# Gather stage of a graph network: two TensorE drains a group in place of semaphore increments on the matmuls

**Profiler page.** How to read it: one execution, slowest core, us unless ns; L and a number is a source line. 1 busy time by engine, 2 the same in 40 slices (tenths; PEclk the granted TensorE clock), 3 DMA queues, 4 the chain that set the end, 5 groups by cost and what they waited for, 6 DMA issues and landing times.

```text
span 5457.3 us, 80203 instructions
## 1 busy us (share of the span) xinstructions
PE 4527.7 (83%) x15181; PEld 2054.8 (38%) x15182; DVE 1866.1 (34%) x7130; ACT 1187.8 (22%) x2852; POOL 3397.3 (62%) x3641
## 2 busy tenths in 40 slices
PE   5578888888888888868888888888888877599999
PEld 4322222222222222232222222223222225488888
DVE  8422222222222222242222222222222238677776
ACT  6201111111111101140111111111111127555555
POOL 0377777777777777647777777777777754411111
PEclk5676666666676666676667666666766668799999
DMA  4743333333333333353333333333333333411111
GB/s 116 224 134 105 105 105 105 105 105 105 105 105 105 105 104 105 89 155 105 105 105 105 105 105 105 105 105 105 105 105 104 105 96 106 149 48 50 48 50 45
DMA packets 261871, 565.11 MB, mean 104 GB/s; under 512 B 67263, under 2 KB 136225, under 8 KB 261794
## 3 DMA queue, kind: packets, MB, share of 16 engines
q0 software_dynamic: 171264, 466.66, 29.4%
q1 hardware_dynamic: 89522, 95.68, 6.2%
q10 hardware_dynamic: 1008, 1.92, 0.1%
HBM read 503.66 MB, written 60.36 MB: 103 GB/s over the span
## 4 chain that ended last, share of the span: by engine, by line
issue 34%; PE 27%; DMA 21%; POOL 10%; DVE 4%; POOLq 1%; ACT 1%; SPq 0%; DVEq 0%; ACTq 0%
DMA ring<-messages,idx_stage 20%; POOL ring L645 10%; PE ps L1703 8%; PE ps L1909 8%; PE ps L1924 4%; PE ps L1724 3%; PE ps L1601 2%; PE ps L1629 1%; POOLq L51 1%; DMA rows_mem<-in_x_dram 1%; ACT acc L825 1%; DVE dinvT L1342 0%; PE ps L1828 0%; DVE dinvT L1333 0%; POOLq L653 0%
## 5 line engine op out<-in xcount | busy, mean ns | idle before, releaser
L645 POOL DMA_INDIRECT ring<-messages,idx_stage x3328 | 3151.0, 947 | 1177.0 <-issue 791.0
L1703 PE MATMUL ps<-ring,onehot_mem 128*64 128x256 f32 x6656 | 2956.5, 553 | 683.3 <-DMA ring<-messages,idx_stage 618.7
L1703 PEld LDWEIGHTS ps<-ring,onehot_mem 128*64 128x64 f32 x6656 | 860.7, 177 | 2411.2 <-DMA ring<-messages,idx_stage 2111.5
L1172 DVE TENSOR_TENSOR acc<-acc,ps 128x128 f32 x832 | 239.8, 288 | 3130.2 <-PE ps L1601 3125.0
L779 ACT ACTIVATE win_rows<-ps 64x256 f32<-64x256 f32 x832 | 313.7, 377 | 1871.3 <-PE ps L1703 1864.7
L1161 DVE TENSOR_SCALAR onehot_mem<-iota_bf,tables 128x64 f32<-128x64 bf16 x3344 | 631.8, 268 | 100.9 <-issue 54.0
L704 POOL DMA_INDIRECT out_dram<-acc x128 | 128.3, 1002 | 587.9 <-DVE acc L1551 406.2
L768 ACT ACTIVATE idx_stage<-tables 128x8 int32 (+1 forms) x420 | 87.4, 209 | 1860.4 <-PE ps L1703 1860.0
L1909 PE MATMUL ps<-acc 128*128 128x256 f32 x2048 | 466.2, 380 | 0.8 <-ACT acc L955 0.8
L1909 PEld LDWEIGHTS ps<-acc 128*128 128x128 f32 x2048 | 384.3, 190 | 53.8 <-issue 1.2
L1601 PEld LDWEIGHTS ps<-ident,win_rows 64*128 64x128 f32 x1664 | 210.6, 177 | 504.9 <-issue 504.9
(11 more groups left out here) (264 smaller groups left out, 2036.7 us busy)
## 6 DMA issues: line engine op xcount, KB each, us to landing
ring<-messages,idx_stage POOLq DMA_INDIRECT x3328, 2.7
rows_mem<-in_x_dram SPq DMA_DIRECT2D x54, 448.0 KB, 4.1
acc<-routed_rows SPq DMA_DIRECT2D x64, 268.0 KB, 3.0
messages<-dinvT SPq DMA_DIRECT2D x23, 448.0 KB, 5.9
dinvT<-in_x_dram SPq DMA_DIRECT2D x22, 448.0 KB, 4.1
messages<-ring SPq DMA_DIRECT2D x19, 448.0 KB, 4.0
dinvT<-dinv_row SPq DMA_DIRECT2D x28, 224.0 KB, 3.4
messages<-rows_mem SPq DMA_DIRECT2D x14, 448.0 KB, 3.9
```

The costliest lines, as they stand in the source:

```text
L645: pool.indirect_dma_start(out=slots[:, s, :], out_offset=None, in_=t_dram[layer], in_offset=bass.IndirectOffsetOnAxis(ap=idx_stage[:, u, s ...
L1172: dve.tensor_tensor(sums(w, WIN), sums(w, WIN), ps[:, 2 + u, 0:KH * WIN].rearrange("p (k w) -> p k w", k=KH), ALU.add).then_inc(ev_fast, 1)
L1703: pe.matmul(ps[0:WIN, u, 0:D], onehot[:, u, j, 0:WIN], slots[:, s, :], start=j == 0, stop=j == CPG - 1).then_inc(chunks_used, 1)
```

**Starting point.**

| what | value |
| --- | --- |
| time, median of 3 | 5460.5 us (5457.96 to 5460.89) |
| the profiled execution's own time | 5459.0 us |
| its span | 5457.3 us |
| its granted TensorE clock, mean | 0.714 |
| PE busy | 4527.7 us (83%) |
| POOL (GpSimd) busy | 3397.3 us (62%) |
| DVE (VectorE) busy | 1866.1 us (34%) |
| ACT (ScalarE) busy | 1187.8 us (22%) |

**Reference program.**

```python
def gcn_conv(x, W, b, src, dst, n_nodes):
    ...
    xw = x @ W
    msg = xw[s] * norm[:, None]
    out = jax.ops.segment_sum(msg, d, num_segments=n_nodes)
    return out + b
...
out = gcn_conv(x, W1, b1, src, dst, N_NODES)
out = jax.nn.relu(batch_norm(out, gamma1, beta1))
out = gcn_conv(out, W2, b2, src, dst, N_NODES)
...
```

**Modification.** In the fast path, the four products of a group carry no increment any more; a drain behind them adds four to `chunks_used` at once. The two transposes of a window carry none either; a drain behind them adds one to `win_turned`. The waits of all readers are as before.

```diff
@@ turn_window
                     for k in range(KH):
-                        last = turn(ps[:, 2 + u, k * WIN:(k + 1) * WIN], win_rows[:, u, k * P:(k + 1) * P])
-                    last.then_inc(win_turned, 1)
+                        turn(ps[:, 2 + u, k * WIN:(k + 1) * WIN], win_rows[:, u, k * P:(k + 1) * P])
+                    pe.drain().then_inc(win_turned, 1)
@@ fast
                         pe.matmul(ps[0:WIN, u, 0:D], onehot[:, u, j, 0:WIN], slots[:, s, :],
-                                  start=j == 0, stop=j == CPG - 1).then_inc(chunks_used, 1)
+                                  start=j == 0, stop=j == CPG - 1)
+                    pe.drain().then_inc(chunks_used, CPG)
                     if not isinstance(g, int) or g > 0:
                         turn_window(g - 1, 1 - u)
```

**After the run.** Slower: a run takes 0.53% more time than it did.

| what | before | after |
| --- | --- | --- |
| time, median of 8 runs each | 5460.0 us | 5488.3 us |
| ratio, 95% interval | | 1.0053 (1.0042 to 1.0064) |
| span of the profiled execution | 5457.3 us | 5489.4 us |
| first to last gather, layer 1 | 2081.3 us | 2095.1 us |
| first to last gather, layer 2 | 2081.6 us | 2095.6 us |

The change made the kernel 28.3 us slower (0.53%). The two traces differ by 32.1 us: 27.7 us between the first and the last gather of the two layers, 1.4 us ahead of the first gather, 0.5 us between the layers and 2.5 us behind the last gather. It grew by 29.2 us, which is enough for the two stages.

The account below looks back on a forecast made before the run. The prediction took GpSimd's gathers, one every 1.25 us, to pace the gather stage (4160 of 5457 us). Stalls of 0.1 to 0.2 us at about 104 linear parts add 10 to 20 us: 5475 us, range 5457 to 5585.

Parts of the forecast that it names:

- GpSimd sets the pace, one gather in 1.25 us: Gather stage: GpSimd's 3328 gathers, 947 ns busy and 0.30 us idle each, take 4160 us of the 5457 us.
- In quiet groups the common free leaves about 2 us, behind a linear part it does not: Eight-place ring: a group's first gather needs all of the group two before; about 2 us remain, except behind linear parts.
- A drain costs 0.2 us, both 0.4 to 0.5 us a group: TensorE, around the transposes: a drain forbids both overlaps with products and adds array latency, estimated at 0.2 us each.
- In the example read from the trace, 0.6 us are left between the end of the products behind a linear part and the wait of the gather that needs their places: Products end at 2106.13, the gather starts at 2107.06, waiting some 0.3 us earlier; drains take about 0.5 of 0.6 us.
- TensorE's work just fits the 5.0 us of a group at 1.2 GHz: TensorE in each group: about 4.6 us of work in 5.0 us, so it stays about on pace with hardly any slack.
- the 0.3 us each from which the prediction expected TensorE to set the pace: Upward case: drains of 0.3 us would make TensorE the pace, adding 0.1 to 0.2 us on 832 groups.
- A stall of 0.1 to 0.2 us at each of about 104 parts, 10 to 20 us in all: GpSimd behind TensorE's linear parts: 0.1 to 0.2 us of stall at each of about 104, so 10 to 20 us.
- If a drain costs under 0.1 us, the slack holds everywhere and the time stays at 5461 us: Other side of the forecast: with drains under 0.1 us, GpSimd keeps 1.25 us a gather and time stays at 5461 us.
- late frees: Ring of eight places: places once free as soon as their chunk is used now wait for the whole group's products.
- The removed increments are on no path: Increments taken off the products and transposes: the prediction said they are on no path and gave no size.

**Why the prediction was right, and which term was too small.**

The main cause of the measured 28.3 us (0.53%) is that GpSimd, which paces the gather stage, has to wait for places of the ring behind TensorE's linear parts, the shares of the linear layer that TensorE does between two groups. Its stalls, the idle time before its gathers beyond the usual 0.30 us, went from 0.4 to 29.6 us. Of these, 22.5 us stand before the first gather of the second group behind a linear part, and each of these gathers starts 0.79 to 0.80 us after the end of the products whose places it waited for. Neither half of the change does this alone: with a common free by the last product and no drains the kernel took 9.1 us more than before, with both drains and a free at each of the first three products 6.6 us more.

- **GpSimd sets the pace, one gather in 1.25 us.** Right. Its gathers kept their 947 ns, and from the first to the last gather of both layers the time grew by 27.7 us, close to the 29.2 us by which the stalls grew.
- **In quiet groups the common free leaves about 2 us, behind a linear part it does not.** Right in kind. In the trace of before, the middle one of the other groups' first gathers came 2.38 us behind the products two groups earlier; of that 1.6 us are slack, by the 0.78 us told below. With half of each linear part left out, and all else as in the change, the stalls behind the parts fell from 22.5 to 3.2 us and the time was 7.1 us over before instead of 28.3 us.
- **A drain costs 0.2 us, both 0.4 to 0.5 us a group.** This term was too small by about half. At one place of each trace where TensorE was not kept waiting and had the full clock, a group's products and the next group's started 2.13 us apart before, 2.61 us with the drain behind the products, 2.53 us with the one behind the transposes and 2.99 us with both: 0.48, 0.40 and 0.86 us. At the low clock both cost 0.7 us a group. The drain behind the transposes also puts 0.45 us between them and a linear part, where there was none. With the frees late, this drain alone cost 25.4 us and the other alone 13.7 us.
- **In the example read from the trace, 0.6 us are left between the end of the products behind a linear part and the wait of the gather that needs their places.** Wrong: 0.15 us were left. The gather came 0.93 us behind the end of the products, and the prediction took off only its usual idle time of 0.3 us. But a gather that waits starts no sooner than 0.78 us behind the end: so do all 5 that stalled there with the common free and no drains, and with drains it is 0.79 to 0.80 us. That the forecast came near all the same is in part luck, since the example was a tight one: over the 98 places that can be compared, the gather came 1.82 us behind the end of the products in the middle case before the change, with 1.0 us to spare.
- **TensorE's work just fits the 5.0 us of a group at 1.2 GHz.** Wrong: with 4.6 us of work and 0.7 us of drains it does not. The drains were also longer than the 0.3 us each from which the prediction expected TensorE to set the pace, at 0.1 to 0.2 us on each of 832 groups, and yet it did not: the granted clock rose, from 0.67 to 0.76 on the mean of the stretch from 400 to 2200 us, and GpSimd kept 1.25 us a gather between its stalls.
- **A stall of 0.1 to 0.2 us at each of about 104 parts, 10 to 20 us in all.** Right in its place, too small in its sum, and spread otherwise: 34 stalls of 0.66 us on the mean. Some parts meet TensorE with slack and cost nothing; at the six places with two parts in a row they reached 2.1 us. A further 7.1 us of stalls, outside this term, were not foreseen.
- **If a drain costs under 0.1 us, the slack holds everywhere and the time stays at 5461 us.** Wrong: with no drain at all the late frees already cost 9.1 us, so even free drains would not have kept the time.
- **The removed increments are on no path.** No trace shows a gain from leaving them out: the gathers of both kernels follow at 1.25 us, and no closer. No run took them out alone.

The time, 5488.3 us, lay in the predicted range of 5457 to 5585 us and on the side that was given the chance of 0.54, slower by more than 0.2%; the step in time was 28.3 us, against 14.5 us forecast.

The Trainium skill, "TensorE: Matmul & The Clock Gate", in "Step-by-step: what each phase is for", says that the last column of a matmul still needs about 128 cycles through the array, and that this overlaps the start of the next matmul in a stream. By that page a drain would lay bare about 53 ns at 2.4 GHz (an estimate, 128 cycles). The traces agree that the overlap is lost, and show 0.40 to 0.48 us from one group's products to the next; the measurement decides.

**What to carry to other kernels.**

A place of a ring is worth as much as the moment at which it is freed: freeing four of eight places together took up to 3.75 us of slack (three gathers of 1.25 us) from the first gather of a group, and it was missed only where the consumer had other work in between. So look for slack at the consumer's longest interruption, not in its quiet stretch, and add up there what several small changes take: here two changes of 9 and 7 us made 28 us together. Read the slack against a gather that really waited and not against the usual idle time: 0.93 us behind the products looked like 0.6 us to spare and was 0.15 us. A drain on TensorE hardly delays the signal (0.80 instead of 0.78 us from the end of the products to the waiting gather); it costs by what it holds back behind it, 0.40 to 0.48 us a group and another 0.45 us of loop instructions before a linear part. An increment on the last matmul of a group left no such gap in the traces.

**What the runs showed of the hardware that was not expected.**

- With the drains' idle time TensorE's granted clock went up, not down. In the stretch from 400 to 2200 us it was 0.67 before, 0.68 with late frees alone, 0.73 and 0.74 with one drain, 0.76 with both, and 0.76 too with both drains and a free at each product, so it goes with the drains. TensorE's busy time there fell from 1521 us before to 1332 us after the change. Here are 5 us stretches after the change with no linear part in them (PE busy is the second time, the granted clock stands behind the five engines): at the low clock, 1.2 GHz, TensorE has more to do than 5 us hold, runs on from 431.57 to 441.25 us without waiting for a gather, and is then granted the full clock, 2.4 GHz.

```profile
431.00:436.00 5.00, 4.44 (x10) 1.32 (x9) 0.97 (x5) 0.32 (x1) 3.78 (x5) 0.50 0.37 105
436.00:441.00 5.00, 4.35 (x11) 1.65 (x10) 0.96 (x5) 0.38 (x1) 3.78 (x5) 0.50 0.36 105
441.00:446.00 5.00, 2.84 (x13) 1.22 (x12) 0.96 (x5) 0.83 (x3) 3.78 (x5) 0.98 0.36 105
```

  Before the change the clock rose 72 times between 400 and 2200 us, 39 of them in a linear part or within 4 us behind it; after the change 103 times, only 26 of them there. That TensorE's falling behind is what brings the full clock is my reading of these rows.

- A gather that waits for TensorE's products starts 0.78 us behind their end when the last product carries the increment (29 stalls, in the kernel with a drain behind the transposes alone), and 0.80 us behind it when a drain does (36 stalls, in the changed kernel). The end is that of the profile's model.

- In the kernels with late frees GpSimd lost some 0.4 us before the second gather of a group, about every 53 groups (4.3 us in the kernel without drains). The trace names nothing that it waited for. At the gathers of this series the kernel before shows 0.25 us once and nothing else, and the one with both drains and a free at each product 1.34 us at that same gather, so late frees bring it out but may not be its only condition. What it is stays open.
